# Projecting only two head pairs in place, and loading half weights first

**Profiler page.** One profiled execution on the slowest core, in us unless ns is written; L12 is line 12 of the kernel. 1 busy time (PEld: TensorE's weight loads), 2 busy tenths in 40 slices (PEclk: granted clock), 3 DMA queues, 4 the chain that ended last, 5 costly groups with the idle time before them and its releaser, 6 DMA issues. The chain is left out here.

```text
span 349.0 us, 5781 instructions; the slowest of 8 cores (342.3 to 349.0 us)
## 1 busy us (share of the span) xinstructions
PE 331.7 (95%) x2052; PEld 184.6 (53%) x2052; DVE 256.8 (74%) x525; ACT 190.1 (54%) x388; POOL 91.2 (26%) x123
## 2 busy tenths in 40 slices
PE   5799999999999999999999999999999998999784
PEld 2145377655564545545555454556554465675552
DVE  7352977798898889897778768776867179846764
ACT  2133333374375368664768775574876656756313
POOL 9700003234334110034240013331001413513432
PEclk9699999999999999999999999999999999999989
DMA  5940008475564660000116000000000000000001
GB/s 108 273 117 0 0 1 150 96 139 87 122 92 66 74 92 1 2 0 21 30 48 183 2 0 0 4 1 2 0 2 0 3 2 3 0 32 32 1 0 60
DMA packets 11004, 16.10 MB, mean 46 GB/s; under 512 B 1504, under 2 KB 5600, under 8 KB 10976
## 3 DMA queue, kind: packets, MB, share of 16 engines
q1 hardware_dynamic: 10976, 15.73, 22.0%
HBM read 8.26 MB, written 2.62 MB: 31 GB/s over the span
## 5 line engine op out<-in xcount | busy, mean ns | idle before, releaser
L1119 ACT ACTIVATE probs<-psum 128x512 f32<-128x512 f32 (+4 forms) x302 | 150.2, 558 | 79.3 <-PE psum L943 76.2
L1254 DVE TENSOR_REDUCE tops<-psum 128x2 f32<-128x1024 f32 x96 | 113.4, 1220 | 21.7 <-PE psum L911 21.1
L943 PE MATMUL psum<-q_st,k_st 128*128 128x512 f32 (+7 forms) x432 | 107.9, 347 | 0.0
L911 PE MATMUL psum<-k_st,q_st 126*128 126x512 f32 (+1 forms) x320 | 100.6, 404 | 1.1 <-DVE tops L1254 0.9
L943 PEld LDWEIGHTS psum<-q_st,k_st 128*128 128x128 f32 x432 | 67.4, 189 | 54.1 <-ACT probs L1119 35.9
L1392 POOL TENSOR_TENSOR probs<-probs,cut 128x256 uint32<-128x256 uint32 x64 | 47.9, 751 | 141.2 <-ACT probs L1119 141.1
L1249 DVE CUSTOM_DVE_ANT_0 psum<-psum,edge 128x256 f32<-128x256 f32 (+1 forms) x128 | 68.5, 583 | 16.3 <-PE psum L911 15.6
L964 PE MATMUL psum<-probs,v_st 128*17 128x512 f32 (+7 forms) x864 | 78.0, 440 | 1.5 <-POOL probs L1392 1.5
L911 PEld LDWEIGHTS psum<-k_st,q_st 126*128 126x128 f32 x320 | 53.6, 190 | 30.8 <-DVE tops L1254 12.4
L964 PEld LDWEIGHTS psum<-probs,v_st 128*17 128x17 f32 x864 | 15.2, 96 | 27.7 <-ACT probs L1119 11.8
L1371 POOL TENSOR_TENSOR parts_k<-w_fT,parts_k 128x512 fp32r<-128x512 f32 x6 | 7.7, 1281 | 54.8 <-ACT w_fT L1067 54.8
(11 more groups left out here) (84 smaller groups left out, 221.5 us busy)
## 6 DMA issues: line engine op xcount, KB each, us to landing
k_st<-parts_k SPq DMA_DIRECT2D x18, 256.0 KB, 5.6
q_st<-q_parts SPq DMA_DIRECT2D x36, 64.0 KB, 2.5
xT<-in_x_t SPq DMA_DIRECT2D x4, 512.0 KB, 10.9
q_parts<-parts_q SPq DMA_DIRECT2D x3, 512.0 KB, 5.6
xqT<-in_xq_t SPq DMA_DIRECT2D x2, 512.0 KB, 10.8
x_res<-in_x_own SPq DMA_DIRECT2D x1, 1024.0 KB, 6.9
out<-x_res SPq DMA_DIRECT2D x3, 256.0 KB, 2.1
w_q<-in_qw SPq DMA_DIRECT2D x1, 256.0 KB, 5.0
```

Of the source, the lines that this page charges most:

```text
L911: last = nc.tensor.matmul(slot(item)[:, half, :keys], q_st[:TOP_ROW, n % QBUFS, p, half, at:at + P], k[:TOP_ROW, pair, kc * CH:kc * CH + k ...
L943: last = nc.tensor.matmul(slot(use)[:, 0, at * cols:(at + 1) * cols], k[:, pair, kb * P:(kb + 1) * P], q_st[:, n % QBUFS, p, half, columns ...
L1119: nc.scalar.activation(probs[:, s % PROBS, h + 1 - n:h + 1, columns(s)], slot(use)[:, 0, :n * cols].rearrange("p (h q) -> p h q", h=n), AC ...
L1254: last = nc.vector.tensor_reduce(top, slot(item)[:, :, :keys], AX_X, ALU.max)
```

**Starting point.**

| what | us or share |
|---|---|
| median of three runs (lowest to highest) | 350.55 (349.82 to 350.66) |
| the profiled execution, its own time | 350.8 |
| its span on the slowest core (cores: 342.3 to 349.0) | 349.0 |
| TensorE busy | 331.7 (95%) |
| VectorE busy | 256.8 (74%) |
| ScalarE busy | 190.1 (54%) |
| GpSimd busy | 91.2 (26%) |
| DMA, 16.10 MB, mean | 46 GB/s |

**Computes.**

```python
Q = split_heads(x @ qw, H); K = split_heads(x @ kw, H); V = split_heads(x @ vw, H)
score = einsum('bhqd,bhkd->bhqk', Q, K) / sqrt(256)
weights = softmax(score - 1e10 * (1 - tril), axis=-1)
attn = merge_heads(einsum('bhqk,bhkd->bhqd', weights, V)) @ ow
x = layernorm(x + attn)
x = layernorm(x + (mx_quantize(x) @ mx_quantize(w).T + bias))
```

**Change tried.** The loads start with the first 128 columns of the query weights and the first queries, then the identity, the first half of the key weights and keys; the edge comes after them, and the second halves of both weights come behind all inputs. Only head pairs 0 and 1 (chunk 0) are lifted. Pairs 2 and 3 of the first queries and of key blocks 0 and 1 now come from projections and DMA as all the others do; for those two key blocks the copy takes pairs 2 and 3 alone. Chunk 0's pieces are taken in another order (first j = 0 and 1 of one pair, then of the other), ScalarE rounds the edge after the first lifts, and the scheduler's costs and priorities are other numbers, from which the order of all work follows.

```diff
 def pieces(n):
     qc = CHUNKS[n][1]
-    return [("piece", n, p, j, kc, min(CH, (2 * j + 2) * P - kc * CH))
-            for j in range(qc * BPC, (qc + 1) * BPC) for kc in range(j // 2 + 1) for p in range(PAIRS)]
+    turns = [(j, kc, p) for j in range(qc * BPC, (qc + 1) * BPC) for kc in range(j // 2 + 1) for p in range(PAIRS)]
+    if n == 0:
+        turns.sort(key=lambda turn: (turn[0] > 1, turn[2] if turn[0] < 2 else 0))
+    return [("piece", n, p, j, kc, min(CH, (2 * j + 2) * P - kc * CH)) for j, kc, p in turns]
...
-LOADED = {"k": (13000, 16700, 22500, 25700), "q": (7800, 29500), "v": 17400}
-QUEUE_FREE = 32000
+LOADED = {"k": (11000, 13500, 17300, 19800), "q": (8000, 22300), "v": 14800}
+QUEUE_FREE = 24500
...
-LIFT_LEAD, K_LEAD, Q_LEAD = 14515, 17211, 8702
+LIFT_LEAD, K_LEAD, Q_LEAD = 15000, 30795, 21554
...
-WAKE_FIRST, WAKE_LINEAR = 3, 3
+WAKE_FIRST, WAKE_LINEAR = 4, 3
 DEPTH = 6
-EARLIER, LATER = {"waiting": 851, "urgent": 300, "piece": 218, "score": 0, "pv": -100}, 145
-WAKE_TIME, WAKE_MARGIN, LATER_FRONT, SPACING = 215, 100, 0, 433
+EARLIER, LATER = {"waiting": 378, "urgent": 853, "piece": 166, "score": 61, "pv": -27}, 759
+WAKE_TIME, WAKE_MARGIN, LATER_FRONT, SPACING = 215, 100, -74, 0
 MASKED = ()
-BEHIND, LEAD = 600, 4000
+BEHIND, LEAD = 2424, 1474
...
-    jobs = [*lift("k", 1, 0, 1), *v(0), *lift("q", 0, 2), *lift("k", 0, 2), *lift("q", 0, 3), *lift("k", 0, 3),
-            *lift("k", 1, 2, 3), *v(1), *keys(0, 1), *asked(0, 1), *v(2), *v(3), *asked(1, 0), *keys(1, 0),
-            *asked(1, 1), *keys(1, 1)]
+    jobs = [*lift("k", 0, 1), *lift("k", 1, 0, 1), *asked(0, 0), *keys(0, 0), *v(0), *v(1), *keys(0, 1), *asked(0, 1), *v(2), *v(3),
+            *asked(1, 0), *keys(1, 0), *asked(1, 1), *keys(1, 1)]
...
-        first = ("lift", "q", 0, d) if oc + qc == 0 else ("queries", n)
-        return first, ("lift", "k", kc, d) if oc == 0 and kc < 2 else ("stack", oc, kc)
+        first = ("lift", "q", 0, d) if n == 0 else ("queries", n)
+        return first, ("lift", "k", kc, d) if g == 0 and kc < 2 else ("stack", oc, kc)
...
-    first = [*lift("q", 0, 0, 1), *lift("k", 0, 0, 1)]
+    first = [*lift("q", 0, 0, 1), *lift("k", 0, 0)]
...
+    flat.append(("edge",))
     while s_next < NSTEP or pv_next < NSTEP:
...
+            def half(t, src, oc):
+                return w[t][:, :, oc * P:(oc + 1) * P], by_block(src)[:, :, oc * P:(oc + 1) * P]
+
+            load(*half("q", qw, 0), q_in[0])
+            load(xqT[:, :, :CH], by_block(xq_t)[:, :, :CH], q_in[0])
             load(ident_raw, ident_d, ident_in)
+            load(*half("k", kw, 0), k_in[0])
+            load(*keys_of(0), k_in[0])
             load(edge_raw, edge_d[:, CH - 2 * P:], edge_in)
-            load(w["q"][:], by_block(qw), q_in[0])
-            load(xqT[:, :, :CH], by_block(xq_t)[:, :, :CH], q_in[0])
-            load(w["k"][:], by_block(kw), k_in[0])
-            load(*keys_of(0), k_in[0])
             load(*keys_of(1), k_in[1])
...
             load(cut[:], cut_d, cut_in)
+            load(*half("q", qw, 1), w_in["q"])
+            load(*half("k", kw, 1), w_in["k"])
             load(bias[:, 0], fb.partition_broadcast(P), bias_in)
...
-                    load(k_st[oc][term * TERM_ROWS:(term + 1) * TERM_ROWS, :, kc * CH:(kc + 1) * CH].bitcast(F32),
-                         parts[t][:, part].bitcast(F32), stacked[oc][kc])
+                    rows, keys = slice(term * TERM_ROWS, (term + 1) * TERM_ROWS), slice(kc * CH, (kc + 1) * CH)
+                    if oc + i == 0:
+                        for d in range(PAIRS, OCP):
+                            load(k_st[oc][rows, d, keys].bitcast(F32), parts[t][d:P:OCP, part].bitcast(F32), stacked[oc][kc])
+                    else:
+                        load(k_st[oc][rows, :, keys].bitcast(F32), parts[t][:, part].bitcast(F32), stacked[oc][kc])
...
-            act.wait_ge(edge_in, LANDED)
-            nc.scalar.activation(edge_r[:, CH - 2 * P:], edge_raw, ACT.Copy).then_inc(edge_ready, 1)
+
+            def round_edge():
+                act.wait_ge(edge_in, LANDED)
+                nc.scalar.activation(edge_r[:, CH - 2 * P:], edge_raw, ACT.Copy).then_inc(edge_ready, 1)
```

More of the change, by code:

```diff
@@ L131 @@
 BANKS = 3
-def turn_of(oc, i):
-    return oc * QC + i
 def pieces(n):
     qc = CHUNKS[n][1]
-    return [("piece", n, p, j, kc, min(CH, (2 * j + 2) * P - kc * CH))
-            for j in range(qc * BPC, (qc + 1) * BPC) for kc in range(j // 2 + 1) for p in range(PAIRS)]
+    turns = [(j, kc, p) for j in range(qc * BPC, (qc + 1) * BPC) for kc in range(j // 2 + 1) for p in range(PAIRS)]
+    if n == 0:
+        turns.sort(key=lambda turn: (turn[0] > 1, turn[2] if turn[0] < 2 else 0))
+    return [("piece", n, p, j, kc, min(CH, (2 * j + 2) * P - kc * CH)) for j, kc, p in turns]
 PE_COLUMN, PAIR_OF_PASSES, PV_COLUMN, PV_FIXED, SWITCH = 0.4515, 858, 1.67, 20, 95
@@ L150 @@
 SIGNAL, BACK = 215, 160
-LOADED = {"k": (13000, 16700, 22500, 25700), "q": (7800, 29500), "v": 17400}
-QUEUE_FREE = 32000
-STACK_TIME, STAGE_TIME, QUERIES_TIME, LANDING = 6300, 1450, 3000, 2000
-LIFT_LEAD, K_LEAD, Q_LEAD = 14515, 17211, 8702
+LOADED = {"k": (11000, 13500, 17300, 19800), "q": (8000, 22300), "v": 14800}
+QUEUE_FREE = 24500
+STACK_TIME, STACK_HALF, STAGE_TIME, QUERIES_TIME, LANDING = 6300, 4000, 1450, 3000, 2000
+LIFT_LEAD, K_LEAD, Q_LEAD = 15000, 30795, 21554
 SHARED = ("shift", "sums", "turn_pair", "proj", "v")
@@ L262, in gives @@
         return [("queries", n) for n, (g, qc) in enumerate(CHUNKS)
-                if n >= PAIRS and g // (NG // IC) == item[2] and qc == item[3]]
+                if n and g // (NG // IC) == item[2] and qc == item[3]]
     def due(item):
@@ L319, in do_job @@
             if t == "k":
-                landed[t] = done["stack", oc, 2 * i + b] = dma(low, STACK_TIME)
+                landed[t] = done["stack", oc, 2 * i + b] = dma(low, STACK_TIME if oc + i else STACK_HALF)
                 flat.append(("stack", *item[1:]))
@@ L329, in gives_chunks @@
     def gives_chunks(oc, i):
-        return [n for n, (g, qc) in enumerate(CHUNKS) if n >= PAIRS and g // (NG // IC) == oc and qc == i]
+        return [n for n, (g, qc) in enumerate(CHUNKS) if n and g // (NG // IC) == oc and qc == i]
     def ask(n):
@@ L337, in ask @@
             return
-        if any(("queries", m) not in flat for m in range(PAIRS, n)):
+        if any(("queries", m) not in flat for m in range(1, n)):
             return
@@ L343, in ask_all @@
     def ask_all():
-        for n in range(PAIRS, len(CHUNKS)):
+        for n in range(1, len(CHUNKS)):
             ask(n)
@@ L539 @@
 LIFT_HIGHS = {item: sum(2 if e[1] == "q" else 1 for e in LIFTS[:k + 1]) for k, item in enumerate(LIFTS)}
+TURNS = {t: [item[2:] for item in ORDER if item[0] == "proj" and item[1] == t] for t in "qk"}
 STAGED = [item[1:] for item in ORDER if item[0] == "stage"]
@@ L611, in build @@
             sem(n) for n in ("v_in", "ident_in", "edge_in", "cut_in", "f_in", "bias_in", "late_in"))
+        w_in = {t: sem(f"w_{t}_in") for t in "qk"}
         filled = sem("filled")
@@ L702, in build, with copies @@
         w_tmp = [a[:, QB - IC:] for a in (quant, power, shifted)]
+        def copies(oc, kc):
+            return TERMS * (PAIRS if (oc, kc // 2) == (0, 0) else 1)
         def low_made(t, oc, i, b):
-            return low_ready[t], turn_of(oc, i) if t == "q" else 2 * (turn_of(oc, i) - 1) + b + 1
+            return low_ready[t], TURNS[t].index((oc, i, b)) + 1
         def parts_read(engine, t, oc, i, b):
+            oc, i, b = TURNS[t][TURNS[t].index((oc, i, b)) - 1]
             if t == "k":
-                turn, b = divmod(2 * turn_of(oc, i) + b - 1, 2)
-                oc, i = divmod(turn, QC)
-                engine.wait_ge(stacked[oc][2 * i + b], TERMS * LANDED)
+                engine.wait_ge(stacked[oc][2 * i + b], copies(oc, 2 * i + b) * LANDED)
             else:
-                oc, i = divmod(turn_of(oc, i) - 1, QC)
                 engine.wait_ge(q_stored, (STAGED.index((t, oc, i)) + 1) * LANDED)
@@ L723, in queries_ready @@
         def queries_ready(n, p):
-            return lifted("q", 0, n * PAIRS + p) if n < PAIRS else (queries_in[n], 2 * TERMS * LANDED)
+            return (queries_in[n], 2 * TERMS * LANDED) if n else lifted("q", 0, p)
         def keys_ready(g, p, kc):
             oc, d = divmod(g * PAIRS + p, OCP)
-            return lifted("k", kc, d) if oc == 0 and kc < 2 else (stacked[oc][kc], TERMS * LANDED)
+            return lifted("k", kc, d) if g == 0 and kc < 2 else (stacked[oc][kc], copies(oc, kc) * LANDED)
         def run(parts):
@@ L849, in proj @@
                     once(k_in[2 * i + b], 2 * LANDED if i + b == 0 else LANDED)
+                if oc:
+                    once(w_in[t], LANDED)
                 pe.wait_ge(*free_for(item))
@@ L1060, in proj @@
                 act.wait_ge(*made(item))
-                if turn_of(oc, i) > 1 or b:
+                if TURNS[t].index((oc, i, b)):
```

(2 more changed lines are left out.)

**Estimate beforehand.** TensorE was taken to bound the kernel behind the front. Front work 6 us and the start 2 us made 8 us, less 1 us handed back: 7 us gained, for 343.5 us, range 338 to 350 us.

**After the run.** New time over old: 0.9682, so faster.

The changed kernel takes 339.32 us (median of four runs, 337.24 to 340.44) against 350.23 us for the kernel before: a ratio of 0.9682, 95% interval 0.9632 to 0.9731. That is 10.9 us less. Forecast were 343.5 us with a range of 338 to 350 us. All times are those of the slowest core, and executions in which the cores of one die show a lower clock or the time lies well above the kernel's fastest are left out, so the run with the new loads alone stands at 348.3 us here and not at the 348.71 us that a later expectation names.

A forecast was written before the change was run, and what follows sets the result against it.

The forecast's parts named there:

- TensorE sets the pace behind the front: Behind the front TensorE is busy 49.33 of 50 us at 150 to 200 us, so front savings reach the end nearly whole.
- Six lifts out, three projections in: In the front, six lifts (11.7 us of TensorE) give way to three projections (5.6 us): net 6 us less.
- The start gives 2 us: At the start, loading half weights first starts the first lift about 1 us earlier; less filler before key lifts saves 1 us.
- The order of the rest: Throughout the kernel the work order is new; 1 us was taken off for what VectorE and ScalarE hand back.
- The way to the other side: Chunk 1's queries take about 14 us through DRAM; VectorE may idle 8 to 10 us, ending at 353 us; chance slower 0.09.

**Why the forecast had the right direction and fell short by 4 us.**

The kernel gained 10.9 us, from 350.2 to 339.3 us. The main cause is that less work for TensorE is left in the front, the stretch before the first chunk's exponentials: three projections (each a whole half of the heads, sent to its place by DMA) take the place of six lifts (each one head pair, projected straight into place). With the six lifts put back in the changed kernel it took 347.1 us, so this part is worth 7.8 us, together with the order of the first chunk's pieces (the scores from which VectorE takes row maxima), which went back too. The rest, 3.2 us, is the start: the kernel before took 348.3 us with only the new order of loads, and 347.0 us with one more idle matmul at the start besides. The new priorities of the scheduler gave nothing in kernels that have the lifts: on the kernel before they took 351.4 us as a whole and 350.8 us when used only behind the front, against 350.2 us.

**"TensorE sets the pace behind the front, so work taken from the front comes off the end nearly whole."** Right, and shown directly. With 24 idle matmuls added to the changed kernel's front TensorE was busy 5.7 us more (mean of the eight cores), and the kernel took 343.7 us, 4.4 us more. In the kernel with only the new loads, a lead of 1.1 us at the second chunk's row maxima is still 1.15 us at the last product with V. The span of every core, less the moment at which its first key lifts end, is 321.3 to 322.8 us before and 314.8 to 316.0 us after.

**"Six lifts out, three projections in: 6 us."** The mechanism was right and the size too small: it measured 7.8 us. The kernel with the lifts back keeps TensorE busy 6.8 us longer than the changed one (325.5 against 318.7 us, mean of the eight cores), not 6 us, and 1.1 us of that are idle matmuls that its scheduler puts in. At the four fifths that the added idle matmuls brought to the end this is about 5.4 us, an estimate. The forecast named VectorE's eight subtractions but gave them no gain: 5.1 us of VectorE work put into the changed kernel's front cost 0.7 us by the slowest core, within the spread, and 1.0 us by the mean over all cores and executions. With both additions the kernel took 344.7 us, 2.5 us short of the one with the lifts back, but it has 1.9 us less of TensorE work. So 1 to 2 us of the 7.8 us stay open; the order of the first chunk's pieces, or the order that the lifts force on the front, could hold them.

**"The start gives 2 us: the first lift 1 us earlier, the filler ahead of the key lifts 1 us shorter."** It gave 3.2 us, and for the second half the forecast named the wrong reason. The 347.0 us were measured with all the filler (seven idle matmuls, 1.83 us) still ahead of the key lifts, and the kernel with the lifts back, which has none there, took 347.1 us. What the forecast left out is TensorE's clock, and the idle matmul that the diff adds at the start (`WAKE_FIRST` from 3 to 4). The trace of before held the sign of it, on its slowest core: the first query lifts took 6.26 us, and two key lifts of the same form take 3.66 us a few microseconds later. The window at 10 to 15 us has a granted clock of 0.50 (third from the end), after 4.36 us in which TensorE had waited for the queries:

```profile
18.84 3.66 PE L879 MATMUL psum<-xT,w_k 128*32 128x512 f32 x24
...
10.00:15.00 5.00, 4.11 (x15) 0.95 (x18) 0.20 (x2) 0.41 (x1) 5.00 (x1) 0.50 1.04 344
```

Five of eight cores of the kernel before took 5.4 to 6.5 us for these lifts, the others 3.66 or 3.67 us; in the changed kernel all eight take 3.66 or 3.67 us. With the new loads alone three of eight still took 5.3 to 6.5 us, and with the fourth idle matmul none did in the execution that was traced, for another 1.3 us of time. The Trainium skill, in "TensorE: Matmul & The Clock Gate", Part 1 (What's actually happening), puts it as "the default state is throttled, and activity releases the throttle". These rows agree in direction: the slowest core with the new loads alone shows 0.50 of the full clock after its wait of 3.37 us, and the slowest core with the fourth idle matmul 1.00 after a wait of 1.33 us.

**"The order of the rest hands 1 us back."** Nothing was handed back that can be seen. Priorities, order and idle matmuls between the pieces all changed, and two kernels that share the loads and the wake but not the priorities took 347.0 and 347.1 us.

**"The way to the other side: chunk 1 waits for its queries' round trip through DRAM, 353 us."** It did not happen. The queries and the first keys of that second chunk are issued by 37.1 us, in the shadow of the first chunk's pieces, and the first chunk's row maxima are complete only at 48.8 us. The forecast compared the trip with the time of the first chunk's pieces alone. TensorE does eight projections of V and two of queries and keys between these pieces, which stretches them to 22 us, from 26.3 us on. The kernel before showed such a stretch already: there the first chunk's pieces run from 22.4 to 54.5 us. The trip itself was also shorter: the stores landed in 2.7 us in the median, not in the 5.6 us of before.

The sum thus missed 1.8 us in the projections, 1.2 us in the start and 1 us in the order: 4 us in all. All three misses fell on the same side, so the result lies near the lower end of the range.

**What to carry to other kernels.**

Where one engine is busy nearly throughout, work taken from it early can count at the end. Look up what a lead at an early milestone is at a late one: here an earlier start of 1.1 us was still 1.15 us at the last product with V, and of 5.4 to 5.7 us of added TensorE work 4.4 us arrived. A lift, which makes one head pair three times over, took TensorE as long (1.95 us) as a projection of four pairs (1.88 us), so only what is needed at once should be made that way, and the rest can afford a detour through DRAM behind it. And look at all cores: the time is that of the slowest, and in the kernel before the slowest was one of the five on which TensorE waited for its first loads and then ran at the lower clock.

**What the runs showed of the hardware.**

In the kernel before TensorE's first useful work began between 7.5 and 11.0 us, depending on the core, in one and the same execution. The three cores that waited 0.72, 1.04 and 2.20 us between the idle matmuls and the first lift did their query lifts in 3.66 or 3.67 us, at the full clock of 2.4 GHz, while the slowest core, after a gap of 4.36 us, did its first lifts mostly at 0.50 of it, 1.2 GHz. With the new loads, one idle matmul of 512 columns more (seven of them took 7.9 us in the changed kernel) left all eight cores of the traced execution at the full clock through these lifts, where three had lost it, and the kernel took 1.3 us less. The length of the wait does not decide it alone: after four idle matmuls one core lost the clock in a wait of 2.63 us (5.09 us for its query lifts, with idle matmuls added to the front), another kept it through 3.47 us (3.66 us, with VectorE work added). In the changed kernel a second gap of this kind shows on one core: core 5 waited 2.29 us for its keys, and its four key lifts took 8.79 us, at 0.70 of the full clock from 15 to 20 us, against 7.15 us on core 4, which had no gap there and 1.00; core 5 was the slowest core of that execution by 3.1 us.
